# One load of x with two neighbouring tokens in each partition, and stores to match

## What was changed

x is read by one load instead of two. The 256 tokens of a core are split over the partitions in pairs: partition p holds tokens 2p and 2p+1, which are 4 KB in a row in memory, so tile 0 is the even tokens and tile 1 the odd ones. The stores write to the same places, in rows that are 4 KB apart in memory rather than 2 KB. One semaphore stands for the whole load, and the statistics of tile 0 wait for it; the wait ahead of tile 1 is gone.

```diff
--- before.py
+++ after.py
@@ -53,8 +53,8 @@
 
     VALUES_READ = 10
 
-    x_tiles = x.rearrange("(t p) e -> t p e", p=P)
-    out_tiles = out.rearrange("(t p) e -> t p e", p=P)
+    x_rows = x.rearrange("(p t) e -> p t e", p=P)
+    out_tiles = out.rearrange("(p t) e -> t p e", p=P)
 
     def upto(blocks, n):
         return sum(b <= n for b in blocks)
@@ -135,7 +135,7 @@
         OUT_PIECES = [(0, slice(0, E), ps_y[:, 0]), (1, slice(0, E // 2), ps_kv[:, 0, 0:E // 2]),
                       (1, slice(E // 2, E), ps_scale[:, 0:E // 2])]
 
-        x_in = [sem(f"x_in{t}") for t in range(TILES)]
+        x_in = sem("x_in")
         gu_in = [sem(f"gu_in{n}") for n in range(NBLK)]
         dn_in = [sem(f"dn_in{n}") for n in range(NBLK)]
         touched_in, up0_in, scales_in, bias_in, wkv_in, wq_in, stored = (
@@ -178,8 +178,7 @@
             def load_down(n):
                 sp.dma_start(w_raw[:, n, DOWN], w_all[n, :, DOWN]).then_inc(dn_in[n], 16)
 
-            for t in range(TILES):
-                sp.dma_start(acc[:, t], x_tiles[t]).then_inc(x_in[t], 16)
+            sp.dma_start(acc[:], x_rows).then_inc(x_in, 16)
             sp.dma_start(w_raw[:, 0, GATE], w_all[0, :, GATE]).then_inc(gu_in[0], 16)
             sp.dma_start(w_raw[:, 0, UP], w_all[0, :, UP]).then_inc(up0_in, 16)
             load_gate_up(1)
@@ -524,13 +523,12 @@
                 def behind(*steps):
                     dve.wait_ge(ln_ops, max(LN_STEPS.index(step) + 1 for step in steps))
 
-                dve.wait_ge(x_in[0], 16)
+                dve.wait_ge(x_in, 16)
                 nc.vector.bn_stats(stats[:, 0], acc[:, 0]).then_inc(ln_ops, 1)
                 behind("stats0")
                 nc.vector.bn_aggr(mean_var[:, 0], stats[:, 0]).then_inc(ln_ops, 1)
                 behind("moments0")
                 nc.vector.tensor_scalar(less_mean[:], mean_var[:, 0, 0:1], -1.0, None, ALU.mult).then_inc(ln_ops, 1)
-                dve.wait_ge(x_in[1], 16)
                 nc.vector.bn_stats(stats[:, 1], acc[:, 1]).then_inc(ln_ops, 1)
                 behind("stats1")
                 nc.vector.bn_aggr(mean_var[:, 1], stats[:, 1]).then_inc(ln_ops, 1)
```

## What the kernel has to compute

```python
xn = _layernorm(x, axis=-1)
x = x + _L0_attn_ref(xn, Wq, bq, Wk, bk, Wv, bv) \
      + _L0_ffn_ref(xn, w1, w1_scale, w3, w3_scale, w2, w2_scale)
...
# attention, per token: q [D, H], k and v repeated from 8 to 32 heads
scores = jnp.einsum('bsdh,bseh->bsde', q, k) / np.float32(np.sqrt(D))
out = jnp.einsum('bsde,bseh->bsdh', jax.nn.softmax(scores, axis=-1), v)
...
# feed-forward, 512 -> 1792 -> 512
h = jax.nn.silu(g) * u
y = linear_dsv3(h, w2, w2_scale)
```

## Where the time went without the edit

| what | value |
|---|---|
| time, median of 2 runs | 78.96 us (78.67 to 79.25) |
| profiled execution: time, and span of its slowest core | 78.73 us, 76.9 us |
| spans of the 8 cores | 76.3 to 76.9 us |
| busy: TensorE matmul, VectorE, GpSimd, ScalarE | 71.7, 64.6, 57.2, 52.8 us |
| chain of waits by engine | PE 85%, DMA 4%, DVE 4% |
| loads of x: two of 256 KB, from issue to landing | 3.2 and 3.4 us |
| stores: 256 KB, 128 KB, 128 KB, median from issue to landing | 2.1 us (the first), 2.0 us (the halves) |
| granted TensorE clock, mean | 1.000 |

### Its profile

How to read it: one execution, slowest core, us unless ns; L and a number is a source line. 1 busy time by engine, 2 the same in 40 slices (tenths; PEclk the granted TensorE clock), 3 DMA queues, 4 the chain that set the end, 5 groups by cost and what they waited for, 6 DMA issues and landing times.

```text
span 76.9 us, 1381 instructions; the slowest of 8 cores (76.3 to 76.9 us)
## 1 busy us (share of the span) xinstructions
PE 71.7 (93%) x476; PEld 64.3 (84%) x476; DVE 64.6 (84%) x91; ACT 52.8 (69%) x112; POOL 57.2 (74%) x42
## 2 busy tenths in 40 slices
PE   3996799999999999999999999999999999999950
PEld 1352689999898999899998989899999989898840
DVE  1078999893699499999999999699999999997660
ACT  0825899969418907959789695999973979992000
POOL 6000196999999995799796969879499999999000
PEclk9999999999999999999999999999999999999999
DMA  0889999999999999999999820000000000000034
GB/s 9 278 144 232 277 276 299 354 296 322 371 350 334 312 329 334 330 333 326 346 321 338 251 84 0 0 0 0 9 0 0 0 0 0 0 0 0 9 125 148
DMA packets 5232, 13.72 MB, mean 178 GB/s; under 512 B 613, under 2 KB 874, under 8 KB 5098
## 3 DMA queue, kind: packets, MB, share of 16 engines
q1 hardware_dynamic: 5184, 13.63, 56.1%
q10 hardware_dynamic: 42, 0.01, 0.1%
HBM read 13.12 MB, written 0.52 MB: 177 GB/s over the span
## 4 chain that ended last, share of the span: by engine, by line
PE 85%; DMA 4%; DVE 4%; ACT 1%; issue 1%
PE ps_u L284 24%; PE ps_g L284 24%; PE ps_y L299 23%; DMA acc<-x 4%; PE ps_kv L246 3%; PE ps_g L246 3%; PE ps_g L269 2%; PE ps_u L269 2%; PE ps_scale L299 1%; PE ps_kv L299 1%; DVE stats L528 1%; PE ps_kv L232 1%; PE ps_y L216 1%; DVE stats L534 1%; ACT xT_hi L374 1%
## 5 line engine op out<-in xcount | busy, mean ns | idle before, releaser
L481 POOL TENSOR_TENSOR gu_lo<-w_raw,gu_hi 128x1024 fp32r<-128x1024 f32 x10 | 24.8, 2481 | 1.1 <-ACT gu_hi L388 1.1
L486 POOL TENSOR_TENSOR dn_lo<-w_raw,dn_hi 128x512 fp32r<-128x512 f32 x14 | 19.2, 1380 | 4.3 <-ACT dn_hi L405 4.2
L388 ACT CAST gu_hi<-w_raw 128x1024 fp32r<-128x1024 f32 x10 | 10.5, 1050 | 4.2 <-DVE w_raw L579 4.2
L579 DVE TENSOR_TENSOR w_raw<-w_raw,ps_scale 128x1024 f32<-128x1024 f32 x10 | 12.1, 1214 | 0.0
L395 ACT ACTIVATE w_raw<-w_raw,scale 128x128 f32<-128x128 f32 x36 | 11.6, 400 | 0.0
L299 PE MATMUL ps_y<-dn_hi,h_hi 128*128 128x512 f32 x26 | 10.3, 395 | 0.0
L299 PE MATMUL ps_y<-dn_hi,h_lo 128*128 128x512 f32 x26 | 10.3, 395 | 0.0
L299 PE MATMUL ps_y<-dn_lo,h_hi 128*128 128x512 f32 x26 | 10.1, 389 | 0.0
L504 POOL TENSOR_TENSOR gu_lo<-w_raw,gu_hi 128x512 fp32r<-128x512 f32 x7 | 8.9, 1292 | 0.7 <-ACT gu_hi L382 0.7
L405 ACT CAST dn_hi<-w_raw 128x512 fp32r<-128x512 f32 x14 | 8.6, 621 | 0.3
L284 PEld LDWEIGHTS ps_g<-xT_hi,gu_hi 128*128 128x128 f32 x52 | 7.8, 189 | 0.8
(11 more groups left out here) (118 smaller groups left out, 140.5 us busy)
## 6 DMA issues: line engine op xcount, KB each, us to landing
w_raw<-w_all SPq DMA_DIRECT2D x13, 512.0 KB, 15.4
w_raw<-w_all SPq DMA_DIRECT2D x16, 256.0 KB, 15.0
wq_raw<-wq SPq DMA_DIRECT2D x1, 1024.0 KB, 13.3
acc<-x SPq DMA_DIRECT2D x2, 256.0 KB, 3.3
wkv<-wkv_all SPq DMA_DIRECT2D x1, 512.0 KB, 10.6
out<-acc SPq DMA_DIRECT2D x1, 256.0 KB, 2.1
out<-acc SPq DMA_DIRECT2D x2, 128.0 KB, 2.0
touched<-w_all ACTq DMA_DIRECT2D x1, 1.0 KB, 2.5
```

The costliest lines, as they stand in the source:

```text
L388: nc.scalar.copy(gu_hi[:, n % GU_RING], w_raw[:, n, GATE:UP + 1]).then_inc(gu_hi_done, 1)
L481: nc.gpsimd.tensor_tensor(gu_lo[:, n % GU_RING], w_raw[:, n, GATE:UP + 1], gu_hi[:, n % GU_RING].bitcast(F32), ALU.subtract).then_inc(gu_l ...
L486: nc.gpsimd.tensor_tensor(dn_lo[:, n % DN_RING], w_raw[:, n, DOWN], dn_hi[:, n % DN_RING].bitcast(F32), ALU.subtract).then_inc(dn_lo_done, 1)
L579: nc.vector.tensor_tensor(w, w, scale_operand(scale_ps[:, n], 0, 2 * KB), ALU.mult).then_inc(gu_scaled, 1)
```

## On the chip

Slower: a run takes 4.3% more time than it did.

The changed kernel takes 82.56 us (median of 12 runs, 81.61 to 83.62) against 78.72 us before (10 runs): a ratio of 1.0429, with an interval of 1.0374 to 1.0484. The profiled execution took 82.4 us, with a span of 80.6 us on its slowest core.

What follows compares the result with a forecast made beforehand. The prediction took TensorE's almost gapless matmul run, whose start hangs on x, to bound the kernel. It summed 78.96 + 0.2 - 0 to 0.2 to about 79.0 us, with a range of 78.5 to 79.6 us.

Steps and rivals of the forecast that it cites:

- the run of matmuls sets the end and only its start can move it: From 9.27 us to the last addition, almost gapless matmul work; the change acts only through its start or the stores behind.
- all of x lands 0.2 us later than the first tile did: At the first statistics: the whole of x lands at about 4.4 us, against 4.22 us for the first tile; 0.2 us added.
- the earlier weight loads lie off the path: On the sync queue: one issue fewer starts weight loads about 0.43 us earlier, with no gain, as weight scaling never waits.
- longer rows bring little: In the load of x: rows of 4 KB gain little, since 361 GB/s was already reached; 0 to 0.2 us taken off.
- the first statistics now wait for all of x: Ahead of tile 0's statistics on VectorE: the wait covers the whole load, adding 0.2 us if the bytes take as long.
- all later steps keep their lengths: Behind the first statistics: every later step takes as long as before, so no time is added there.
- the stores cost nothing: At the kernel's end: stores keep their packets and sizes and only their addresses move; 0 us.
- The slower end named beforehand: At x's load: alone at 186 GB/s it takes 2.8 us, ending near 80.0 us; slower by over 2% had chance 0.04.

## Review

### Why the prediction was wrong

The main cause: on one core of each pair the single load of x is complete late, on the slowest 2.5 us later than the first tile was, because the weight loads issued close behind it hold up its last rows, and the first statistics wait for all of x. TensorE, idle meanwhile, then runs its first matmuls at half clock, which costs another 1.2 us. On the slowest core, 2.51 us and 1.19 us make up the 3.70 us by which the last addition comes later. With the weight loads held back until x was in, x was there by 4.9 us on every core.

- That the run of matmuls sets the end and only its start can move it: right. The first full gate block and the last addition are later by the same 3.70 us (13.20 to 16.90 us, 74.21 to 77.91 us).
- That all of x lands 0.2 us later than the first tile did: this is the step that failed. The first tile landed at 4.22 us on the core of the profile; the whole lands at 6.72 us on the slowest core. The second load's old landing, 4.4 us, was taken as that of the whole, but it had been measured with the first weight load issued 0.49 us later (at 1.72 us before, at 1.23 us after), and it was the landing of one core, where the time is that of the latest of eight. Even with the two loads and the weights as before, the second load landed between 4.4 and 5.3 us over the cores when the first statistics were made to wait for it.
- That the earlier weight loads lie off the path: wrong, and it is the same mistake from the other side. The weights themselves were not waited for, but they run beside x. With the first weight load held back from 1.23 to 1.97 us, and nothing else altered, the statistics started by 5.04 us on every core and not by 6.75 us; with no weight load until x was in, by 4.93 us. In the changed kernel the slowest core had moved about 660 KB by 4.8 us, more than the 524 KB of x, and still lacked eight of x's 128 rows of 4 KB.
- That longer rows bring little: the loss is not theirs either. One load in the old order, with rows of 2 KB, took 87.53 us where the kernel before took 83.62 us on the same chip, with x up to 6.1 us on its way.
- That the first statistics now wait for all of x: right, and this part alone is small. Before, the second tile was wanted 1.01 us after the first (statistics at 4.25 and 5.26 us), which hid its later landing. The kernel before, with only that wait moved, took 79.66 us against 78.80 us: a ratio of 1.010 (1.0036 to 1.0165) out of 1.043.
- That all later steps keep their lengths: right from the first full gate block on, wrong just before it, where the sum had no term for the clock. TensorE, idle for 2.65 us ahead of the transposes and not 0.91 us, was granted 0.50, its 1.2 GHz level, from 10.70 to 13.90 us, and four matmuls took 1.47 us, not 0.90 us. With ten more warm-up matmuls in that idle time the clock stayed at 2.4 GHz, x was as late as before, and the ratio fell to 1.026. The Trainium skill, "TensorE: Matmul & The Clock Gate", Part 1, says that the clock follows how busy the engine has recently been; the trace agrees, with 0.50 after the idle time and 1.00 without it.
- That the stores cost nothing: right; 2.7 us from the last addition to the end in both.
- The slower end named beforehand, one load running at 186 GB/s, is not what happened: 236 GB/s moved from 2.00 to 4.80 us, but not all of it was x, and with the weights held back x's 524 KB moved in 1.9 to 2.5 us on all cores. By its own numbers it also gives less than the 80.0 us named: 2.8 us from 1.9 us on end at 4.7 us, 0.5 us behind the first tile's 4.22 us, or about 79.5 us.

That one core of each pair is hit shows in the changed kernel (late on 0, 2, 4 and 7), in the single load with 2 KB rows (1, 2, 5 and 7) and in the kernel with more warm-up (1, 3, 5 and 7), always with a partner that has x in 3.2 to 4.0 us. With no weights behind x, no core takes more than 4.1 us. The Trainium skill, "HBM Reference", section Specifications, has two cores of a pair share the bandwidth of one memory; the pattern agrees with a shared path, with 5.9 us on core 0 beside 3.8 us on core 1.

The traces' records of single transfers, one for each row, show two steps of it. On the late cores of the changed kernel x's first row starts 0.4 to 0.7 us after that of the partner (2.14 to 2.48 us, not 1.78 to 1.81 us), and this is so with no weights behind x as well, on three of the four pairs. So the late core's last rows of x, under way at 4 us and later, fall among the weight rows, which move from 3.7 us on, where the partner's rows are in by 4.3 us. On three of the four late cores (0, 2 and 7) some of these rows then took 0.8 to 2.1 us and not 0.16 us; on the slowest, x's last five rows started only after that. In the two runs that held the weights back no row of x took over 0.91 us. That the weight loads delay x is thus shown; why single rows take so long is not. Weight rows are not the only way to it: three of the first rows on the slowest core took 1.3 to 1.4 us before any weight row moved, and with x in two halves and no weight load under way, five rows on one core took 1.4 to 2.1 us.

The split of the 4.3% is rough: about 1.0% for the wait, 1.7% for the clock (1.043 to 1.026) and the rest, 1.6%, for the later landing; the first two each have an interval of over half a per cent to either side.

### What to carry to other kernels

In this kernel the load that the first work waits for was not only as long as its bytes: with the bulk loads 0.43 us behind it, it took 3.4 to 5.9 us over the cores, and with none behind it 3.2 to 4.1 us. So before an issue ahead of bulk loads is removed, ask what will then run beside the urgent load. Where the work can begin on a part, keep an urgent load split, and read its landing on all cores, not on the one in the profile, before merging it. Where TensorE starts behind a wait, price the wait twice: once as idle time (2.51 us here), and once as the matmuls at half clock that may follow it (1.19 us).

### What the runs showed of the hardware

- A load of x in two halves of 64 partitions has both halves at hand only at 5.5 to 6.8 us, with no other bulk load under way, where one load of the same rows over 128 partitions has x at hand by 4.9 us.
- A few rows held up the whole load: on the slowest core of the changed kernel 120 of x's 128 rows had moved by 4.8 us, the last at 6.42 us, and from 4.80 to 6.00 us the core moved only 73 GB/s. The Trainium skill, "DMA: Bandwidth & Descriptors", section "Why a DMA increments its semaphore by 16 and not by 1", says that the engines of one load finish independently and only the full count means that all has landed; the trace agrees, with x landing at 6.72 us, 0.30 us behind its last row.
- The fall of the clock did not follow the length of the idle time strictly. In the run with two halves and weights behind them, core 0 fell to 0.50 after 1.96 us idle, and core 1 stayed at 1.00 after 2.77 us.
- One core of a pair began to receive x later than the other: with no weight load behind x the first row began to move at 2.39, 2.03, 2.37 and 2.40 us on cores 1, 3, 4 and 7 and at 1.80 to 1.84 us on their partners. Before the change it was 1.97 to 2.07 us beside 1.82 us.
